# Attention-LSTM step: selection matmul with swapped operands, then a DVE transpose

## The chip, the cores and the metric

The kernel runs on one core of a Trainium2 chip. The metric is the device time of one execution in microseconds, lower is better. The engines are PE (TensorE), DVE (VectorE), ACT (ScalarE), POOL (GpSimd) and SP (SyncE, which issues the DMAs here).

## The reference

A decoder of two layers on 4 sequences of 512 tokens of width 256, all in float32. The part that matters is an LSTM with attention inside every step, so that no step can begin before the one before it has ended:

```python
def attend(h):
    q = h @ Wq.T
    scores = jnp.einsum('bc,bsc->bs', q, context)
    alpha = jax.nn.softmax(scores, axis=-1)
    ctx = jnp.einsum('bs,bsc->bc', alpha, context)
    return jnp.tanh(jnp.concatenate([ctx, h], axis=-1) @ Wout.T + b_out)

def step(carry, x_t):
    h, c, attn = carry
    inp = jnp.concatenate([x_t, attn], axis=-1)
    gates = inp @ W_ih.T + b_ih + h @ W_hh.T + b_hh
    i, f, g, o = jnp.split(gates, 4, axis=-1)
    c = jax.nn.sigmoid(f) * c + jax.nn.sigmoid(i) * jnp.tanh(g)
    h = jax.nn.sigmoid(o) * jnp.tanh(c)
    out = attn_out = attend(h)
    return ((h, c, attn_out), out)
```

This runs over 512 time steps for a batch of 4. Ahead of it stands a linear recurrence, behind it layer norms, a mixture of experts, an RWKV scan, cross attention and a second mixture.

## The kernel before

`attention_lstm_phase` first computes keys, values and the x part of all gates, then runs the 512 steps in a hardware loop whose body holds `UNROLL` = 2 steps. Each engine has a program of its own, written out by hand, and semaphores order them; `wait_ge(name, t + 1)` means "the t-th step of that work is done".

The state is kept in two chunks of 128 hidden features (`KC` = 2). Matmuls are made in sets of four (`QUARTERS`), quarter j writing PSUM partitions 32j and up (`STRIP` = 32), so that the four run side by side in the array.

One step, in the order of PE's queue:

- `scores`: the hidden state `hid` against `keys`, into `part_ps`; DVE takes the maxima, ACT the exponentials into `expo`.
- `turn`, `context` and `hidden_part`: the weights are turned, the values are summed into `ctx_ps`, together with the hidden state's share of the output projection. The batch's rows and their partial sums stand on several partitions of each strip of 32.
- ACT and DVE scale `ctx_ps` into `out_row` (128 x 256). ACT writes columns 0 to 127 (line 847) and 128 to 191 (line 849), DVE columns 192 to 255 (line 932). `out_row_ready[0]` is raised by the first, `out_row_ready[1]` by the other two.
- `select(0)` and `select(1)` (line 742) sum over the partitions that belong to one batch row, with the mask `sel_batch` (128 x 4), and leave the result with features on partitions and batch on columns, in `attn_ps[o]` (128 x 4, in PSUM). They raise `attn_summed[o]`. Between the two stand `half_hid(0, 1)` and `half_hid(1, 1)`, the hidden state's part of the next gates.
- ACT's tanh (line 853) writes `attn[:, o, :]` and raises `attn_ready[o]`.
- `gates`: first `o_gate_x_hid` (x and hidden parts of the o gate, which need no attention), then a wait for `attn_ready[0]`, `half_attn(0, 0)`, a wait for `attn_ready[1]`, `half_attn(1, 0)` (which raises `half_ready[0]`), then the other half, then the o gate's attention part. All of these are recorded at line 668.
- DVE's `turn_half` (line 860) transposes each half of the gates out of PSUM in blocks of 32 x 32, ACT takes their tanh (line 829), and DVE and ACT make the new cell and the new `hid` (lines 865 to 878), which begins the next step.

POOL adds `attn` to the residual (line 947), off to the side. SP loads the x part of a later step (line 647) when `o_gate_x_hid` has read the present one. All of `part_ps` is zeroed once before the loop.

Of the kernel before, what the change touches and what calls it, by code (L numbers as in the profile page):

```python
# [11 lines left out]
ACT = mybir.ActivationFunctionType  # L12
# [3 lines left out]
P = 128  # L16
BATCH, SEQ, DIM = 4, 512, 256
KC = DIM // P
# [4 lines left out]
STRIP = P // QUARTERS  # L23
# [368 lines left out]
def attention_lstm_phase(nc, d, g):  # L392
# [14 lines left out]
    with Scope(nc) as s:  # L407
# [143 lines left out]
        sel_batch = masks[:, SEL:SEL + BATCH]  # L551
# [3 lines left out]
        with Scope(nc) as q:  # L555
            xg = q.sb("lstm_xg", [P, UNROLL, GATE_W])
            attn = q.sb("lstm_attn", [P, KC, SPACE * BATCH])
# [19 lines left out]
            inverse = q.sb("lstm_inverse", [P, 1])  # L577
            factor = q.sb("lstm_factor", [P, 1])
            out_row = q.sb("lstm_out_row", [P, DIM])
            half_ps = [q.ps(f"lstm_half{k}_ps", [P, NB])[:, 0:HALF_W] for k in range(KC)]  # L580
            part_ps = [q.ps(f"lstm_part{n}_ps", [P, NB]) for n in range(PARTS)]
            HALF_P = P // 2
# [3 lines left out]
            ctx_ps = [ctx_bank[n][:, 0:c.stop - c.start] for n, c in enumerate(ctx_cols)]  # L586
            PIECES = len(ctx_cols)
            o_gate_ps = ctx_bank[0][:, P:P + QW]
            attn_ps = [part_ps[o][:, P:P + BATCH] for o in range(KC)]
            score_ps = [part_ps[n][:, 0:P] for n in range(PARTS)]  # L590
            turned_ps = [part_ps[n][:, 2 * P:2 * P + 2 * BATCH] for n in range(PARTS)]
            xg_zeroed = q.sem("lstm_xg_zeroed")
# [25 lines left out]
            ctx_ready = [q.sem(f"lstm_ctx{n}_ready") for n in range(PIECES)]  # L618
            out_row_ready = [q.sem(f"lstm_out_row{o}_ready") for o in range(KC)]
            attn_summed = [q.sem(f"lstm_attn{o}_summed") for o in range(KC)]  # L620
            attn_ready = [q.sem(f"lstm_attn{o}_ready") for o in range(KC)]
            attn_kept = q.sem("lstm_attn_kept")
            block = q.block()

            def by_batch(ap):

                return ap[..., 0:SPACE * BATCH:SPACE]
# [12 lines left out]
            def by_part(ap):  # L640
                return ap.rearrange("p (a c) -> p a c", a=PARTS)
# [19 lines left out]
            def _(pe):  # L661
# [76 lines left out]
                def select(o):  # L738

                    for j in range(QUARTERS):  # L740
                        lo = o * P + j * STRIP
                        mm = pe.matmul(attn_ps[o][j * STRIP:(j + 1) * STRIP, :], out_row[:, lo:lo + STRIP], sel_batch,
                                       start=True, stop=True)
                    mm.then_inc(attn_summed[o], 1)

# [24 lines left out]
                with pe.Fori(0, SEQ // UNROLL) as i:  # L770
                    for u in range(UNROLL):
                        t = i * UNROLL + u
# [42 lines left out]
            @block.scalar  # L815
            def _(act):
                act.wait_ge(zeroed, 1)
                act.activation(tanh_c[:, 0, :], cell[:, 0, GATES - 1, :], ACT.Tanh)
                for o in range(KC):
                    act.sem_inc(attn_ready[o], 1)  # L820
                with act.Fori(0, SEQ // UNROLL) as i:
                    for u in range(UNROLL):
                        t = i * UNROLL + u

                        def half_gates(k):

                            act.wait_ge(half_turned[k], t + 1)
                            turned = gates[:, k, :].rearrange("p (n s) -> p n s", n=GATES - 1)
                            act.activation(cell[:, k, 0:GATES - 1, :], by_batch(turned), ACT.Tanh).then_inc(half_tanh[k], 1)  # L829

                        half_gates(0)
                        act.wait_ge(o_ready, t + 1)
                        act.activation(o_row[:, :], o_gate_ps, ACT.Tanh).then_inc(o_tanh, 1)
                        half_gates(1)
                        for k in range(KC):
                            act.wait_ge(c_ready[k], t + 1)
                            act.activation(tanh_c[:, k, :], cell[:, k, GATES - 1, :], ACT.Tanh, scale=0.5).then_inc(c_tanh[k], 1)
                        for part in range(PARTS):
                            act.wait_ge(max_ready, 2 * t + part + 1)
                            act.activation(expo[:, part, :], score_ps[part], ACT.Exp, bias=neg_max[:, part:part + 1],  # L840
                                           accum_out=total[:, part:part + 1]).then_inc(exp_ready, 1)
                        act.wait_ge(max_all_ready, t + 1)
                        act.activation(by_part(shrink[:, :]), spread_values(spread_max[:, :]), ACT.Exp, scale=-1.0,
                                       bias=neg_max_all[:, :]).then_inc(shrink_ready, 1)
                        act.wait_ge(ctx_ready[0], t + 1)
                        act.wait_ge(factor_ready, t + 1)
                        act.mul(out_row[:, 0:P], ctx_ps[0], factor[:, 0:1]).then_inc(out_row_ready[0], 1)  # L847
                        act.wait_ge(ctx_ready[1], t + 1)
                        act.mul(out_row[:, ctx_cols[1]], ctx_ps[1], factor[:, 0:1]).then_inc(out_row_ready[1], 1)
                        act.wait_ge(attn_kept, t + 1)  # L850
                        for o in range(KC):
                            act.wait_ge(attn_summed[o], t + 1)
                            act.activation(by_batch(attn[:, o, :]), attn_ps[o], ACT.Tanh).then_inc(attn_ready[o], 1)  # L853

            @block.vector
            def _(dve):
# [35 lines left out]
                with dve.Fori(0, SEQ // UNROLL) as i:  # L892
                    for u in range(UNROLL):
                        t = i * UNROLL + u
                        turn_half(t, 0)
                        turn_half(t, 1)
                        cell_products(t, 0)
                        new_cell(t, 0)
                        dve.wait_ge(o_tanh, t + 1)
                        dve.transpose(o_col[:, :, :].rearrange("p k s -> p (k s)"), o_row[:, :]).then_inc(o_turned, 1)  # L900
                        cell_products(t, 1)
                        new_hidden(t, 0)
                        new_cell(t, 1)
                        new_hidden(t, 1)
                        for part in range(PARTS):
                            dve.wait_ge(scores_ready, 2 * t + part + 1)
                            dve.tensor_reduce(neg_max[:, part:part + 1], score_ps[part], AX_X, ALU.max, negate=True)\  # L907
                               .then_inc(max_ready, 1)
                        keep_turned(t, 0)
                        dve.wait_ge(max_ready, 2 * t + 2)  # L910
                        dve.transpose(spread_blocks(spread_max[:, :]), every_row(neg_max[:, :])).then_inc(max_spread, 1)
                        dve.wait_ge(max_spread, t + 1)
                        dve.tensor_reduce(neg_max_all[:, :], spread_values(spread_max[:, :]), AX_XY, ALU.min)\
                           .then_inc(max_all_ready, 1)
                        dve.wait_ge(exp_ready, 2 * t + 2)
                        dve.transpose(spread_blocks(spread_total[:, :]), every_row(total[:, :])).then_inc(total_spread, 1)
                        keep_turned(t, 1)
                        dve.wait_ge(shrink_ready, t + 1)
                        dve.wait_ge(total_spread, t + 1)
                        dve.scalar_tensor_tensor(out=by_part(weighed[:, :]), in0=by_part(shrink[:, :]), scalar=1.0,  # L920
                                                 in1=spread_values(spread_total[:, :]), op0=ALU.mult, op1=ALU.mult,
                                                 accum_out=total_sum[:, :]).then_inc(total_ready, 1)
                        dve.scalar_tensor_tensor(out=own_terms[:, :], in0=shrink[:, :], scalar=1.0, in1=own_part,
                                                 op0=ALU.mult, op1=ALU.mult, accum_out=own_shrink[:, :])
                        dve.wait_ge(total_ready, t + 1)
                        dve.reciprocal(inverse[:, :], total_sum[:, :]).then_inc(inverse_ready, 1)
                        dve.wait_ge(inverse_ready, t + 1)
                        dve.tensor_scalar(factor[:, :], own_shrink[:, :], inverse[:, 0:1], hidden_rows, ALU.mult, ALU.add)\
                           .then_inc(factor_ready, 1)
                        dve.wait_ge(ctx_ready[2], t + 1)  # L930
                        dve.wait_ge(factor_ready, t + 1)
                        dve.tensor_scalar(out_row[:, ctx_cols[2]], ctx_ps[2], factor[:, 0:1], None, ALU.mult)\  # L932
                           .then_inc(out_row_ready[1], 1)
                for k in range(KC):
                    turn_half(SEQ, k)

# [1560 lines left out]
```

## Time and profile before

| | |
|---|---|
| median of 3 runs | 5906.69 us (5905.07 to 5910.4) |
| profiled execution, its own time | 5910.4 us |
| its span, first to last instruction | 5908.6 us |
| PE busy | 5314.3 us, 90% of the span |
| DVE busy | 3430.5 us, 58% |
| ACT busy | 2067.0 us, 35% |
| POOL busy | 351.8 us, 6% |
| mean granted clock of PE | 0.964 |

Busy time is the time covered by an engine's instructions. A float32 matmul is two load records and two matmul records in this trace. PE's matmuls overlap, and the ends of their records are modelled, so starts are the surer numbers. "PEld" rows are PE's loads of the stationary operand, "PE" rows the matmuls; the shape in the middle of such a row is the stationary operand (rows * columns), the next one the moving operand. The timeline merges neighbouring instructions of one kind: the start is that of the first one in the window asked for, the count says how many are in the row.

### The profile page before, as it was taken

To read this page: it belongs to the slowest core of one execution; us is meant where nothing else is said; L and a number is where in the kernel's file an instruction comes from. 1 tells how busy PE (TensorE), PEld (TensorE's weight loads), DVE (VectorE), ACT (ScalarE), POOL (GpSimd) and SP (SyncE) were. 2 spreads that over 40 slices of the span, in tenths; PEclk is the share of its full clock that TensorE was granted. 3 is DMA by queue.
4 is the path that set the end of the run, shared out by engine and by line. 5 is a ranking of instruction groups with operands and counts; after the bars stand their busy time and mean duration, and the time that the engine had idled before them with its cause. 6 is when DMAs were issued, how large, how long until landed. Compare 5 with 4: busy or idle time off the path is not lost. (4 is left out here: it accounts for less than half of the span.)

```text
span 5908.6 us, 383286 instructions
## 1 busy us (share of the span) xinstructions
PE 5314.3 (90%) x171160; PEld 3808.5 (64%) x171160; DVE 3430.5 (58%) x15410; ACT 2067.0 (35%) x7989; POOL 351.8 (6%) x811
## 2 busy tenths in 40 slices
PE   6899999999999999999999999998887879797989
PEld 2477777777777777777777777776634334344433
DVE  4355555545554555555554545554598999999931
ACT  3144444444444444444444444443222122223221
POOL 0000000000000000000000000000111111112100
PEclk8999999999999999999999999999888889898989
DMA  1100000000000000000000000001211101010111
GB/s 71 59 2 2 2 2 2 2 2 2 2 2 2 2 2 2 2 2 2 2 2 2 2 2 2 2 2 42 77 47 38 43 23 50 29 50 29 50 39 53
DMA packets 45131, 111.57 MB, mean 19 GB/s; under 512 B 8160, under 2 KB 10208, under 8 KB 44528
## 3 DMA queue, kind: packets, MB, share of 16 engines
q1 hardware_dynamic: 43600, 109.39, 6.0%
q10 hardware_dynamic: 1440, 1.06, 0.1%
q8 instruction: 46, 0.75, 0.1%
q14 instruction: 45, 0.37, 0.0%
HBM read 99.90 MB, written 10.52 MB: 19 GB/s over the span
## 5 line engine op out<-in xcount | busy, mean ns | idle before, releaser
L709 PE MATMUL lstm_part_ps<-lstm_keys,lstm_hid 128*4 128x128 f32 x32768 | 1025.1, 273 | 206.5 <-DVE lstm_hid L878 206.5
L725 PE MATMUL lstm_ctx_ps<-lstm_values,lstm_alpha 128*4 128x128 f32 (+1 forms) x49152 | 1051.7, 237 | 0.0
L709 PEld LDWEIGHTS lstm_part_ps<-lstm_keys,lstm_hid 128*4 128x4 f32 x32768 | 769.9, 86 | 430.8 <-DVE lstm_hid L878 416.0
L725 PEld LDWEIGHTS lstm_ctx_ps<-lstm_values,lstm_alpha 128*4 128x4 f32 x49152 | 901.6, 86 | 94.0
L907 DVE TENSOR_REDUCE lstm_neg_max<-lstm_part_ps 128x1 f32<-128x128 f32 x1024 | 298.6, 292 | 679.5 <-PE lstm_part_ps L709 679.5
L840 ACT ACTIVATE lstm_expo<-lstm_part_ps,lstm_neg_max 128x128 f32<-128x128 f32 x1024 | 375.9, 367 | 863.2 <-DVE lstm_neg_max L907 863.2
L860 DVE STREAM_TRANSPOSE lstm_gates<-lstm_half_ps 128x96 f32<-128x96 f32 x1026 | 290.6, 283 | 577.5 <-PE lstm_half_ps L668 553.5
L668 PE MATMUL lstm_half_ps<-lstm_w_hid,lstm_hid 128*13 128x96 f32 x16384 | 607.1, 245 | 0.0
L668 PE MATMUL lstm_half_ps<-lstm_w_attn,lstm_attn 128*13 128x96 f32 x16448 | 434.6, 246 | 0.0
L1940 ACT ACTIVATE mix_gated<-mix_gate_ps 115x512 f32<-115x512 f32 (+2 forms) x200 | 112.6, 563 | 778.9 <-PE mix_gate_ps L1668 778.8
L847 ACT ACTIVATE lstm_out_row<-lstm_ctx_ps,lstm_factor 128x128 f32<-128x128 f32 x512 | 188.1, 367 | 543.4 <-PE lstm_ctx_ps L725 543.4
L829 ACT ACTIVATE lstm_cell<-lstm_gates 128x12 f32<-128x12 f32 x1024 | 224.1, 219 | 410.7 <-DVE lstm_gates L860 410.7
L668 PEld LDWEIGHTS lstm_half_ps<-lstm_w_hid,lstm_hid 128*13 128x13 f32 x16384 | 366.8, 94 | 0.0
L1677 PE MATMUL mix_up_ps<-mix_xw,mix_ring 128*115 128x512 f32 (+2 forms) x704 | 322.6, 582 | 47.9 <-DVE mix_weighted L2244 39.2
L1668 PE MATMUL mix_gate_ps<-xT,mix_ring 128*115 128x512 f32 (+3 forms) x800 | 363.6, 578 | 0.0
L1697 PE MATMUL mix_down_ps<-mix_weighted,mix_ring 115*128 115x512 f32 (+3 forms) x800 | 357.7, 570 | 0.8 <-DVE mix_weighted L2244 0.7
L668 PEld LDWEIGHTS lstm_half_ps<-lstm_w_attn,lstm_attn 128*13 128x13 f32 x16448 | 323.5, 94 | 19.3 <-issue 0.2
L947 POOL TENSOR_TENSOR xT<-xT,lstm_attn 128x8 f32 x512 | 104.9, 205 | 3735.5 <-ACT lstm_attn L853 3735.5
L932 DVE TENSOR_SCALAR lstm_out_row<-lstm_ctx_ps,lstm_factor 128x64 f32<-128x64 f32 x512 | 145.5, 284 | 309.3 <-PE lstm_ctx_ps L725 309.3
L668 PE MATMUL lstm_half_ps<-lstm_xg,lstm_masks 128*13 128x96 f32 x8224 | 306.5, 249 | 9.9 <-DMA lstm_xg<-xg_rows 8.7
L2217 DVE TENSOR_TENSOR rw_terms<-rw_state,rw_sc 128x384 f32<-128x384 f32 x512 | 299.2, 584 | 6.7
L734 PEld LDWEIGHTS lstm_part_ps<-lstm_ident,lstm_expo 128*32 128x32 f32 x8192 | 175.5, 109 | 165.1 <-ACT lstm_expo L840 165.1
(324 smaller groups left out, 8320.1 us busy)
## 6 DMA issues: line engine op xcount, KB each, us to landing
mix_ring<-in_sm_chunks SPq DMA_DIRECT2D x120, 358.0 KB, 2.9
mix_ring<-in_mix_chunks SPq DMA_DIRECT2D x80, 384.0 KB, 3.0
lstm_xg<-xg_rows SPq DMA_DIRECT2D x514, 16.0 KB
xg_rows<-lstm_xg_tile SPq DMA_DIRECT2D x16, 512.0 KB, 2.6
ctxT<-in_ctxT SPq DMA_DIRECT2D x1, 2048.0 KB, 14.7
out_xT<-xT SPq DMA_DIRECT2D x4, 512.0 KB, 3.8
xT<-in_xT SPq DMA_DIRECT2D x1, 1536.0 KB, 9.8
lstm_w_x<-in_lstm_w_x SPq DMA_DIRECT2D x1, 1024.0 KB, 7.3
```

The source lines that it names most:

```text
L668: mm = pe.matmul(ps[j * STRIP:j * STRIP + ROWS, :], rows, w[:, j * HID + cols.start:j * HID + cols.stop], start=start, stop=stop)
L709: mm = pe.matmul(part_rows(score_ps[part], b), hid[:, k, lo:lo + SPACE], keys[:, k, b * SRC + c * P:b * SRC + (c + 1) * P], start=(n == 0 ...
L725: mm = pe.matmul(part_rows(ctx_ps[n], b), alpha[:, b, c, SPACE - 1 - c:2 * SPACE - 1 - c], values[:, b * SC + c, ctx_cols[n]], start=(c == ...
L829: act.activation(cell[:, k, 0:GATES - 1, :], by_batch(turned), ACT.Tanh).then_inc(half_tanh[k], 1)
L840: act.activation(expo[:, part, :], score_ps[part], ACT.Exp, bias=neg_max[:, part:part + 1], accum_out=total[:, part:part + 1]).then_inc(ex ...
L847: act.mul(out_row[:, 0:P], ctx_ps[0], factor[:, 0:1]).then_inc(out_row_ready[0], 1)
L860: dve.transpose(gates[:, k, :], half_ps[k]).then_inc(half_turned[k], 1)
L907: dve.tensor_reduce(neg_max[:, part:part + 1], score_ps[part], AX_X, ALU.max, negate=True)\
L1668: mm = pe.matmul(gate_ps[0:m, 0:width], ring[:, at, k * e:k * e + m], token_block(x, i)[:, k, :], start=(k == 0), stop=(k == KC - 1))
L1677: mm = pe.matmul(up_ps[0:m, 0:width], ring[:, at, lo:lo + m], xw[:, k, 0:width] if x.weighted(n) else token_block(x, i)[:, k, :], start=(k ...
L1697: mm = pe.matmul(down_ps[:, o_, 0:width], ring[0:m, gn % RING, lo + o_ * P:lo + (o_ + 1) * P], gw[0:m, gn % 2, 0:width], start=(n == 0), s ...
L2217: dve.tensor_tensor(terms[:, :, :, :], before.unsqueeze(1).to_broadcast([P, 3, HALF, HD]), sc[:, parity, UNIT_KEY:RECV + 1, t, :].unsqueez ...
```

## The change

`select` swaps the roles of its two operands: the mask's 4 columns become the stationary operand, 32 columns of `out_row` the moving one. Its result is then batch on partitions (4 of each strip of 32) and features on 32 columns. DVE transposes that in blocks of 32 x 32 from PSUM into a new SBUF tile `attn_in`, and ACT's tanh reads `attn_in` instead of PSUM. `attn_summed[o]` is now waited for by DVE, and ACT waits for a new semaphore, `attn_turned[o]`. Both transposes stand in DVE's program behind line 932, the last of the step.

```diff
+            attn_in = q.sb("lstm_attn_in", [P, KC, STRIP])
...
-            attn_ps = [part_ps[o][:, P:P + BATCH] for o in range(KC)]
+            attn_ps = [part_ps[o][:, P:P + STRIP] for o in range(KC)]
...
+            attn_turned = [q.sem(f"lstm_attn{o}_turned") for o in range(KC)]
...
                     for j in range(QUARTERS):
                         lo = o * P + j * STRIP
-                        mm = pe.matmul(attn_ps[o][j * STRIP:(j + 1) * STRIP, :], out_row[:, lo:lo + STRIP], sel_batch,
+                        mm = pe.matmul(attn_ps[o][j * STRIP:j * STRIP + BATCH, :], sel_batch, out_row[:, lo:lo + STRIP],
                                        start=True, stop=True)
                     mm.then_inc(attn_summed[o], 1)
...
                         for o in range(KC):
-                            act.wait_ge(attn_summed[o], t + 1)
-                            act.activation(by_batch(attn[:, o, :]), attn_ps[o], ACT.Tanh).then_inc(attn_ready[o], 1)
+                            act.wait_ge(attn_turned[o], t + 1)
+                            act.activation(by_batch(attn[:, o, :]), attn_in[:, o, 0:BATCH], ACT.Tanh).then_inc(attn_ready[o], 1)
...
                         dve.tensor_scalar(out_row[:, ctx_cols[2]], ctx_ps[2], factor[:, 0:1], None, ALU.mult)\
                            .then_inc(out_row_ready[1], 1)
+                        for o in range(KC):
+                            dve.wait_ge(attn_summed[o], t + 1)
+                            dve.transpose(attn_in[:, o, :], attn_ps[o]).then_inc(attn_turned[o], 1)
```

## Rows read from the trace of the kernel before

**Rows 1.** The page, part 1: busy time and share of the span.

```profile
PE 5314.3 (90%) x171160; PEld 3808.5 (64%) x171160; DVE 3430.5 (58%) x15410; ACT 2067.0 (35%) x7989; POOL 351.8 (6%) x811
```

**Rows 2.** Stretches: length, busy time by engine, granted clock, DMA share, GB/s.

```profile
2000.00:3000.00 1000.00, 941.71 (x43253) 772.25 (x43255) 502.51 (x3075) 415.59 (x1872) 27.26 (x133) 1.00 0.01 2
4100.00:5908.00 1808.00, 1509.21 (x4637) 755.43 (x4635) 1403.34 (x3514) 421.89 (x756) 237.48 (x271) 0.90 0.16 47
```

**Rows 3.** Line 853: duration ns (least/median/most), first and last start.

```profile
L853 ACT ACTIVATE lstm_attn<-lstm_part_ps x1024: 177/177/180, 267.0 to 4095.0; 128x4 f32<-128x4 f32 x171
```

**Rows 4.** Timeline of one step's tail: start, us, instruction, idle before and its releaser.

```profile
2505.85 0.17 DVE L884 COPY lstm_alpha<-lstm_part_ps 128x8 f32<-128x8 f32 x1 [0.21 <-PE lstm_part_ps L734]
...
2507.21 0.28 DVE L932 TENSOR_SCALAR lstm_out_row<-lstm_ctx_ps,lstm_factor 128x64 f32<-128x64 f32 x1 [0.60 <-PE lstm_ctx_ps L725]
...
2507.55 0.18 ACT L853 ACTIVATE lstm_attn<-lstm_part_ps 128x4 f32<-128x4 f32 x1 [0.22 <-PE lstm_part_ps L742]
...
2507.91 0.18 ACT L853 ACTIVATE lstm_attn<-lstm_part_ps 128x4 f32<-128x4 f32 x1 [0.18 <-PE lstm_part_ps L742]
...
2508.57 0.61 DVE L860 STREAM_TRANSPOSE lstm_gates<-lstm_half_ps 128x96 f32<-128x96 f32 x2 [1.07 <-PE lstm_half_ps L668]
...
2508.89 0.22 ACT L829 ACTIVATE lstm_cell<-lstm_gates 128x12 f32<-128x12 f32 x1 [0.80 <-DVE lstm_gates L860]
```

**Rows 5.** Timeline in windows of 0.02 us: the attention sums of the next gates.

```profile
2507.93 0.17 PEld L668 LDWEIGHTS lstm_half_ps<-lstm_w_attn,lstm_attn 128*13 128x13 f32 x8
2507.99 0.27 PE L668 MATMUL lstm_half_ps<-lstm_w_attn,lstm_attn 128*13 128x96 f32 x4
...
2508.07 0.49 PE L668 MATMUL lstm_half_ps<-lstm_w_attn,lstm_attn 128*13 128x96 f32 x13
...
2508.14 0.10 PEld L668 LDWEIGHTS lstm_half_ps<-lstm_w_attn,lstm_attn 128*13 128x13 f32 x2
```

**Rows 6.** Timeline in such windows: selection, its neighbours, last matmuls before a reader.

```profile
2507.18 0.16 PEld L742 LDWEIGHTS lstm_part_ps<-lstm_masks,lstm_out_row 128*32 128x32 f32 x8
...
2507.24 0.19 PE L742 MATMUL lstm_part_ps<-lstm_masks,lstm_out_row 128*32 128x4 f32 x4
...
2507.27 0.24 PE L668 MATMUL lstm_half_ps<-lstm_w_hid,lstm_hid 128*13 128x96 f32 x1
...
2507.55 0.11 PEld L742 LDWEIGHTS lstm_part_ps<-lstm_masks,lstm_out_row 128*32 128x32 f32 x2
...
2507.59 0.18 PE L742 MATMUL lstm_part_ps<-lstm_masks,lstm_out_row 128*32 128x4 f32 x3
...
2507.64 0.17 PE L742 MATMUL lstm_part_ps<-lstm_masks,lstm_out_row 128*32 128x4 f32 x1
...
2505.58 0.18 PE L734 MATMUL lstm_part_ps<-lstm_ident,lstm_expo 128*32 128x8 f32 x1
...
2508.25 0.49 PE L668 MATMUL lstm_half_ps<-lstm_w_attn,lstm_attn 128*13 128x96 f32 x12
```

**Rows 7.** Groups by form, 1000 to 4000 us: busy us, mean ns, idle before, releaser.

```profile
L907 DVE TENSOR_REDUCE lstm_neg_max<-lstm_part_ps 128x1 f32<-128x128 f32 x801 | 233.6, 292 | 530.6 <-PE lstm_part_ps L709 530.6
L860 DVE STREAM_TRANSPOSE lstm_gates<-lstm_half_ps 128x96 f32<-128x96 f32 x802 | 227.1, 283 | 448.9 <-PE lstm_half_ps L668 430.1
...
L837 ACT ACTIVATE lstm_tanh_c<-lstm_cell 128x4 f32<-128x4 f32 x802 | 164.8, 206 | 154.5 <-DVE lstm_cell L871 121.0
...
L853 ACT ACTIVATE lstm_attn<-lstm_part_ps 128x4 f32<-128x4 f32 x802 | 142.3, 177 | 159.8 <-PE lstm_part_ps L742 159.8
L884 DVE COPY lstm_alpha<-lstm_part_ps 128x8 f32<-128x8 f32 x802 | 138.3, 172 | 81.9 <-PE lstm_part_ps L734 81.9
...
L900 DVE STREAM_TRANSPOSE lstm_o_col<-lstm_o_row 128x64 f32<-128x64 f32 x401 | 95.0, 237 | 0.0
```

**Rows 8.** Who waited for whom, 1000 to 4000 us: us in total, times, longest.

```profile
POOL xT L947 <- ACT lstm_attn L853: 2920.0, 401, 7.4
...
PE lstm_part_ps L709 <- DVE lstm_hid L878: 162.2, 401, 0.4
```

## The prediction

> **What bounds the kernel now.** I read the page first: PE is the busiest engine, 90% of the span [rows 1], but that is the time covered by overlapping matmuls and says nothing yet about who waits for whom. The table of stretches shows two kernels in one: the recurrence at a granted clock of 1.00, and what follows it at 0.90 [rows 2]. The change touches only the recurrence. Its line 853 appears 1,024 times, from 267.0 to 4095.0 us, which is two for each of 512 steps [rows 3]. From the first to the last are 511 steps and the 0.36 us between the two tanh of one step (2507.55 and 2507.91 [rows 4]), so a step takes (3828.0 - 0.36) / 511 = 7.49 us, and 512 of those are 3,835 us. Whatever the change adds to a step counts 512 times if it lies on the chain from one step to the next, and not at all otherwise.
>
> So the question is one wait. The tail of a step in order of time [rows 4]: DVE scales the last quarter of `out_row` (2507.21 + 0.28 = 2507.49), PE's loads for `select(1)` begin at 2507.55 [rows 6], ACT starts the tanh of chunk 1 at 2507.91 and ends at 2508.09. The close look at PE shows its weight loads for the last attention sums beginning at 2507.93 (chunk 0), and the next batch not before 2508.14, 0.05 after that tanh has ended [rows 5]. That is the wait for `attn_ready[1]`. From there it goes straight on: DVE turns the gates at 2508.57, ACT takes their tanh at 2508.89 [rows 4]. Nothing of the next step's gates is left to do before `attn_ready[1]`: the o gate's x and hidden parts and chunk 0's sums stand ahead of it in PE's queue and are done or under way. PE has almost no hole there either (its matmul rows run on), so the chain and PE's stream are level: something earlier gains little, something later is paid in full.
>
> **The change, term by term, all on that chain.** Each price is a step's, in ns.
>
> 1. The selection matmuls. There are as many as before (4 per `select`, two records each), but the roles are swapped: stationary is now 4 columns of the mask instead of 32 of `out_row`, moving is 32 columns instead of 4. PE does such a set in two rounds of four records. In `select(0)`, which starts on an idle array, the first loads stand at 2507.18, the second round's matmuls at 2507.24 and the following `half_hid` at 2507.27: 0.06 for the first round, 0.03 for the second [rows 6]. I read the longer first round as the 32-column load being waited for. With 4 columns to load it should last as long as its moving columns take. Two rounds of 96 moving columns start 0.08 apart (2507.99, 2508.07 [rows 5]), 0.85 ns a column; 32 columns are 27 ns, no longer than the 0.03 that a round takes now. So `select(0)` loses about 25, and the whole PE stream behind it moves up by that, `select(1)` included: its weights stand loaded from 2507.55 while its first matmul starts at 2507.59, behind the stream [rows 6]. In `select(1)` both rounds stay at 0.03. **-25**; bounds 0 and -50.
>
> 2. From the last selection matmul to its reader. Now it is 2507.64 to 2507.91, 0.27, ACT reading after 4 moving columns. To DVE the trace has 0.27 after 8 columns (2505.58 to 2505.85) and 0.32 after 96 (2508.25 to 2508.57) [rows 4, 6]. For 32 I interpolate to 0.28: **+10**; bounds 0 and +50.
>
> 3. The new DVE transpose, 128x32 out of PSUM. Not in the trace. Transposes cost 283 at 96 columns from PSUM and 237 at 64 from SBUF; DVE reading PSUM costs 172 at 8 columns (copy) and 292 at 128 (reduce), 1.0 ns a column [rows 7]. From 283, 64 columns less: **+219**. Bounds: 172, as for the small copy, and 283, if the width does not matter.
>
> 4. A new hand-over DVE to ACT. L860 ends at 2508.57 + 0.283 = 2508.85, ACT starts at 2508.89 [rows 4, 7]: **+35**.
>
> 5. The tanh now reads SBUF. L853 costs 177 from PSUM; the same size from SBUF (L837) costs 206 [rows 7]: **+29**; bounds 0, if only the operation's size counts, and +29.
>
> Sum: -25 + 10 + 219 + 35 + 29 = +268 ns a step, times 512 = +137 us. At the bounds: -50 + 0 + 172 + 35 + 0 = +157 (80 us) and 0 + 50 + 283 + 35 + 29 = +397 (203 us).
>
> The page "VectorE: DVE Perf Modes" of the Trainium skill, in its section on the TRN2 errata, prices a ScalarE read of SBUF at 224 cycles against 172 from PSUM at 1.2 GHz, 43 ns apart where the rows have 29; and a VectorE read of PSUM at 120 cycles plus one per column at 0.96 GHz, 158 ns for 32 columns where I take 219. By the page's two figures the sum would be +221 ns a step, 113 us. The 8-column copy, 172 ns here against 133 by the page, speaks for the rows. The time would be 6020 us.
>
> The rest is covered. The chunk-0 transpose: DVE is free from 2507.49 and `select(0)` is read by ACT at 2507.55 now, so it runs about 2507.54 to 2507.76, then ACT's tanh to 2508.00; PE takes it at 2508.05 instead of 2507.93, and its sums (eight loads in 0.17 [rows 5]) end long before chunk 1 arrives at 2508.41. It also leaves DVE free before `select(1)` is done (2507.90). Were that cover gone, a second +219 would follow. Nothing queues behind DVE's two new waits but the next step's `turn_half`, which needs the result anyway; behind ACT's waits stands `half_gates`, the same; POOL's add waits 7.28 us a step already (2920.0 over 401 [rows 8]) and is late to nobody, and SP's load of the next x is issued after the o gate's first sums, which don't wait for attention. The unused columns and rows that are turned cost nothing extra beyond the 32.
>
> The profiled execution took 5910.4 us, its span 5908.6; the median of the three runs is 5906.7, 0.06% below. 5906.7 + 137 gives **6043 us**, slower by 2.3%.
>
> **Rivals.**
> - *Dear transpose* (0.16): the transpose has a fixed price near 283, or the hop behind 32 moving columns is like that behind 96. For: no 32-column transpose is shown. 6065 to 6110 us.
> - *Cheap transpose* (0.11): its price is the copy's 172, and the selections save up to 50. 5987 to 6025 us.
> - *Faster* (0.03): the wait for `attn_ready[1]` is not what decides; PE's stream hides transpose and tanh. It decides if PE had at least 0.27 us of work left between the wait for chunk 0 and that for chunk 1. Then only the shorter rounds would show, -25 to -50 ns a step, 5881 to 5894 us. The page "TensorE: Matmul & The Clock Gate" (LDWEIGHTS) says a load costs its columns over 1.2 GHz, 27 ns for 32 and 3 for 4, which is the gain meant here. Against: chunk 0's sums are eight loads in 0.17, and the second batch already stands back to 2508.14 [rows 5].
> - *Nothing to measure* (0.01): half of that hidden; 5895 to 5919.
> - *The clock* (0.02): PE now pauses some 0.2 us more a step; if the granted clock then fell in the recurrence to the 0.90 of the later stretch [rows 2], PE's busy time of 7.05 us a step (942 of 1,000) would stretch by up to 1/0.90, 0.78 us, up to 6440 us. Against: the clock is 1.00 now although PE pauses 0.40 us a step for `hid` (162.2 over 401 [rows 8]), longer than the new pause.
>
> The forecast has 0.67, its own range 6025 to 6065. The range for 8 in 10 takes in half of the dear and part of the cheap one: 6012 to 6090. A change within 0.2% (12 us) can't be told from none here. Slower 0.96, same 0.01, faster 0.03.
>
> **What the changed profile would show.** A new DVE row of 1,024 transposes 128x32, near 219 ns each (term 3); the tanh at 206 (term 5) and waiting for DVE, not PE; the weight loads of `select` shorter than the 0.11 of one now [rows 6], its matmul records not; 0.28 from the last selection matmul to DVE (term 2); a step of 7.76 us; PE waiting some 0.2 us at the first gates of chunk 1; the stretch after the recurrence unchanged. I am wrong if the step grows by less than 0.2 or more than 0.35 us, most likely through the transpose's price, or if PE's busy rows show chunk 1's sums not waiting.

## The result and the profile after

The changed kernel takes 6038.8 us (median of 4 runs, 6036.6 to 6039.16), the kernel before 5905.9 in the same measurement: ratio 1.022, interval 1.0207 to 1.0233. Slower by 132.9 us, or 260 ns for each of the 512 steps. The forecast was 6043.

The stretch of the recurrence and the one behind it [rows 2]:

```profile
2000.00:3000.00 1000.00, 943.93 (x41838) 742.95 (x41834) 541.09 (x3227) 409.54 (x1808) 26.43 (x129) 1.00 0.01 2
...
4230.00:6038.00 1808.00, 1506.96 (x4640) 755.56 (x4640) 1403.68 (x3514) 422.23 (x756) 239.32 (x271) 0.90 0.16 47
```

The second one holds the same work at the same clock: nothing moved behind the recurrence. From the first to the last tanh of `attn` are 3960.3 us now (266.7 to 4227.0) and 3828.0 before [rows 3], 132.3 more, so the recurrence holds the whole loss. In the first, PE's matmul count in 1,000 us has fallen from 43,253 to 41,838, by a factor 0.967, which is a step of 7.49 us become 7.74.

One step's tail in the timeline of the changed kernel, set against [rows 4]; line numbers have moved by 2 to 5:

```profile
2506.84 0.28 DVE L934 TENSOR_SCALAR lstm_out_row<-lstm_ctx_ps,lstm_factor 128x64 f32<-128x64 f32 x1 [0.61 <-PE lstm_ctx_ps L727]
...
2507.12 0.22 DVE L938 STREAM_TRANSPOSE lstm_attn_in<-lstm_part_ps 128x32 f32<-128x32 f32 x1
...
2507.43 0.55 ACT L855 ACTIVATE lstm_attn<-lstm_attn_in 128x4 f32<-128x4 f32 x2 [0.47 <-DVE lstm_attn_in L938]
2507.52 0.22 DVE L938 STREAM_TRANSPOSE lstm_attn_in<-lstm_part_ps 128x32 f32<-128x32 f32 x1 [0.18 <-PE lstm_part_ps L744]
2507.69 0.13 PEld L670 LDWEIGHTS lstm_half_ps<-lstm_w_attn,lstm_attn 128*13 128x13 f32 x8
...
2508.03 0.46 PEld L670 LDWEIGHTS lstm_half_ps<-lstm_w_attn,lstm_attn 128*13 128x13 f32 x24 [0.21 <-ACT lstm_attn L855]
...
2508.46 0.61 DVE L862 STREAM_TRANSPOSE lstm_gates<-lstm_half_ps 128x96 f32<-128x96 f32 x2 [0.72 <-PE lstm_half_ps L670]
```

Count from the start of the last `out_row` piece (2506.84 here, 2507.21 before). The gates' transpose follows after 1.62 us, 1.36 before: 0.26, the whole of the loss. The wait is where it was looked for: PE's weight loads for chunk 1's sums, 0.93 after that start before, stand at 1.19 now, behind 0.21 us in which PE loads nothing and which the trace puts to the tanh of `attn`. Before, that wait was all but invisible, since PE's stream reached the same point at the same time.

Groups by form, 1000 to 4000 us (busy us, mean ns), beside [rows 7]:

```profile
L938 DVE STREAM_TRANSPOSE lstm_attn_in<-lstm_part_ps 128x32 f32<-128x32 f32 x774 | 167.8, 217 | 69.5 <-PE lstm_part_ps L744 69.5
L855 ACT ACTIVATE lstm_attn<-lstm_attn_in 128x4 f32<-128x4 f32 x774 | 161.7, 209 | 230.4 <-DVE lstm_attn_in L938 181.3
```

And from narrow windows of the timeline, as [rows 6], the last selection matmul and the first sums behind `select(0)`:

```profile
2507.25 0.19 PE L744 MATMUL lstm_part_ps<-lstm_out_row,lstm_masks 128*4 128x32 f32 x1
...
2506.87 0.25 PE L670 MATMUL lstm_half_ps<-lstm_w_hid,lstm_hid 128*13 128x96 f32 x2
```

2507.25 to DVE at 2507.52 is 0.27, as it was from the matmul to ACT. And `half_hid` starts 0.03 after the `out_row` piece, against 0.06 before (2507.27 to 2507.21): the PE stream has moved up. At the last matmul of `select(1)` some 0.02 of that is left: it starts 0.41 after the piece, 0.43 before (2507.64 to 2507.21).

### The profile page after: what moved, and what is told of

Read it like the earlier page. It is cut to its first block and busy times, and to the rows that moved or that the text cites. A ratio compares the mean times of both kernels' runs of the same rounds, so it can differ in the third digit from the quotient of the medians.

```text
span 6037.1 us, 384310 instructions
## 1 busy us (share of the span) xinstructions
PE 5442.3 (90%) x171160; PEld 3792.5 (63%) x171160; DVE 3651.2 (60%) x16434; ACT 2098.9 (35%) x7989; POOL 353.7 (6%) x811
## 5 line engine op out<-in xcount | busy, mean ns | idle before, releaser
L670 PE MATMUL lstm_half_ps<-lstm_w_attn,lstm_attn 128*13 128x96 f32 x16448 | 525.8, 248 | 0.0
L670 PEld LDWEIGHTS lstm_half_ps<-lstm_w_attn,lstm_attn 128*13 128x13 f32 x16448 | 300.1, 93 | 155.7 <-ACT lstm_attn L855 107.0
L855 ACT ACTIVATE lstm_attn<-lstm_attn_in 128x4 f32<-128x4 f32 x1024 | 213.9, 209 | 304.8 <-DVE lstm_attn_in L938 239.9
```

The source lines that it names most:

```text
L670: mm = pe.matmul(ps[j * STRIP:j * STRIP + ROWS, :], rows, w[:, j * HID + cols.start:j * HID + cols.stop], start=start, stop=stop)
L855: act.activation(by_batch(attn[:, o, :]), attn_in[:, o, 0:BATCH], ACT.Tanh).then_inc(attn_ready[o], 1)
```

## The experiments

All were timed in five rounds or more against the kernel before on the same chip; "over before" is the median less that of before in the same measurement, and the step is that divided by 512. The changed kernel stands at +132.9 us, +260 ns.

| kernel | us | ratio to before (interval) | over before, us | a step, ns |
|---|---|---|---|---|
| chunk1_only | 6047.4 | 1.0241 (1.0227 to 1.0255) | +142.1 | +278 |
| chunk0_only | 5946.2 | 1.0072 (1.0059 to 1.0086) | +40.8 | +80 |
| wide_mask | 6048.6 | 1.0242 (1.0228 to 1.0256) | +143.3 | +280 |
| psum_dest | 6028.4 | 1.0207 (1.0193 to 1.0221) | +123.1 | +240 |
| copy_instead | 6018.5 | 1.0195 (1.0181 to 1.0209) | +115.8 | +226 |
| chunk0_kept_last | 5913.3 | 1.0017 (1.0008 to 1.0026) | +10.4 | +20 |
| after_kept_last | 6034.7 | 1.0223 (1.0209 to 1.0237) | +131.9 | +258 |
| hid_first | 5891.7 | 0.9982 (0.9973 to 0.9991) | -11.0 | -22 |
| hid_first_48 | 5886.8 | 0.9972 (0.9962 to 0.9982) | -16.1 | -31 |

### Which chunk costs: chunk1_only

```diff
                     for j in range(QUARTERS):
                         lo = o * P + j * STRIP
-                        mm = pe.matmul(attn_ps[o][j * STRIP:j * STRIP + BATCH, :], sel_batch, out_row[:, lo:lo + STRIP],
-                                       start=True, stop=True)
+                        if o == 1:
+                            mm = pe.matmul(attn_ps[o][j * STRIP:j * STRIP + BATCH, :], sel_batch, out_row[:, lo:lo + STRIP],
+                                           start=True, stop=True)
+                        else:
+                            mm = pe.matmul(attn_ps[o][j * STRIP:(j + 1) * STRIP, 0:BATCH], out_row[:, lo:lo + STRIP], sel_batch,
+                                           start=True, stop=True)
...
-                        for o in range(KC):
+                        for o in (1,):
                             dve.wait_ge(attn_summed[o], t + 1)
                             dve.transpose(attn_in[:, o, :], attn_ps[o]).then_inc(attn_turned[o], 1)
```

ACT reads chunk 0 from PSUM as before.

> Only chunk 1 (the one that gates the next step) goes through the swapped selection and the DVE transpose; chunk 0 is selected and read as in the kernel before. Theory A (the chain through chunk 1 sets the step, chunk 0's transpose is covered, and select(0)'s narrower weight load gives 27 ns back): the whole chain cost stays and the 27 ns are gone, so +286 ns a step against before, 146 us, 6052 us: slower than the changed kernel by 13 us. Theory B (both transposes cost, each about half): 5970 to 5975 us. Theory C (the give-back is not select(0)'s): equal to the changed kernel, 6039 us.

Measured 6047.4, +278 ns a step. With one transpose fewer the kernel is not faster but about 9 us slower than the changed one: chunk 0's transpose costs it nothing, and chunk 0's swapped selection gave something back, though less than the 13 us that theory A put on it. The two intervals overlap (1.0227 to 1.0255 against 1.0207 to 1.0233), so that gain rests on the trace of wide_mask, below, as well. Theory B is out by over 70 us.

### The other half: chunk0_only

The same edit with the chunks exchanged: `if o == 0`, `for o in (0,)`.

> Only chunk 0 is transposed; chunk 1 is selected and read as before. Theory A: chunk 0's sums now start at 0.85 us after the last out_row piece instead of 0.72, and chunk 1's must queue behind them on PE and its tanh behind chunk 0's on ACT, so PE's own stream becomes the path: +86 to +100 ns a step, 44 to 51 us, 5950 to 5957 us. The cover that hides it in the changed kernel (chunk 1 being later still) is gone here. Theory B (each transpose costs half): 5970 to 5975 us. If chunk 0 were free in itself: 5892 us, before minus the 27 ns of the narrower load.

Measured 5946.2, +80 ns a step: 4 us under the lower end of theory A's figure, and far from the other two. Chunk 0 is not free in itself; it is free in the changed kernel because chunk 1 is later still. The two halves, 40.8 and 142.1, do not add up to 132.9, as they would if each transpose had a price of its own. In the trace PE's loads of both chunks' sums run on without a hole once chunk 0 is there, and the gates' transpose comes 1.44 us after the `out_row` piece (2535.94):

```profile
2536.22 0.22 DVE L946 STREAM_TRANSPOSE lstm_attn_in<-lstm_part_ps 128x32 f32<-128x32 f32 x1
...
2536.53 0.21 ACT L860 ACTIVATE lstm_attn<-lstm_attn_in 128x4 f32<-128x4 f32 x1 [0.47 <-DVE lstm_attn_in L946]
2536.64 0.16 ACT L863 ACTIVATE lstm_attn<-lstm_part_ps 128x4 f32<-128x4 f32 x1
2536.79 0.62 PEld L670 LDWEIGHTS lstm_half_ps<-lstm_w_attn,lstm_attn 128*13 128x13 f32 x32
...
2537.38 0.28 DVE L870 STREAM_TRANSPOSE lstm_gates<-lstm_half_ps 128x96 f32<-128x96 f32 x1 [0.94 <-PE lstm_half_ps L670]
```

A hole shows here that I had not forecast: the transpose ends at 2536.22 + 0.216 = 2536.44, and the tanh starts only at 2536.53, 0.09 later, where a hand-over, from the end of an instruction on one engine to the start of the one on another that waited for it, takes 0.035 elsewhere (DVE to ACT, term 4 of the prediction). The run chunk0_kept_last, below, goes after it.

### Is it the number of stationary columns: wide_mask

```diff
-MASKS = PLACE + ROWS
+MASKS = STRIP
...
-                        mm = pe.matmul(attn_ps[o][j * STRIP:j * STRIP + BATCH, :], sel_batch, out_row[:, lo:lo + STRIP],
+                        mm = pe.matmul(attn_ps[o][j * STRIP:(j + 1) * STRIP, :], masks[:, SEL:SEL + STRIP], out_row[:, lo:lo + STRIP],
```

> The changed kernel with 32 stationary columns instead of 4: the mask tile is taken with the columns that follow the first 4, whose sums land on rows that nobody reads. Everything else is as in the changed kernel. Theory A (a 32-column load takes some 27 ns and holds up the first round of select(0)): +25 ns a step, 13 us, 6052 us. Rival (the give-back comes from swapping the roles, not from the number of stationary columns): 6039 us, as the changed kernel. The trace should show the first half_hid matmul behind select(0) at 57 ns after the last out_row piece starts instead of 30.

Measured 6048.6, +20 ns a step over the changed kernel where 25 were expected. The trace has the place:

```profile
2595.58 0.16 PEld L744 LDWEIGHTS lstm_part_ps<-lstm_out_row,lstm_masks 128*32 128x32 f32 x8
...
2595.61 0.28 DVE L934 TENSOR_SCALAR lstm_out_row<-lstm_ctx_ps,lstm_factor 128x64 f32<-128x64 f32 x1 [0.60 <-PE lstm_ctx_ps L727]
...
2595.67 0.25 PE L670 MATMUL lstm_half_ps<-lstm_w_hid,lstm_hid 128*13 128x96 f32 x2
```

With 32 stationary columns `half_hid` starts 0.06 after the `out_row` piece again, as before the change, not 0.03. The roles are still swapped here, so it is the width of the load, met on an idle array: a load record of `select` has a median of 108 ns with 32 stationary columns and 84 with 4. By the page "TensorE: Matmul & The Clock Gate" of the Trainium skill (LDWEIGHTS), a load of 32 columns takes an estimated 27 ns and one of 4 columns 3. The trace agrees with the difference: 24 ns between the records.

### Where the tanh's 31 ns are: psum_dest

```diff
-            attn_in = q.sb("lstm_attn_in", [P, KC, STRIP])
...
+            attn_in = [part_ps[o][:, 3 * P:3 * P + STRIP] for o in range(KC)]
...
-                            act.activation(by_batch(attn[:, o, :]), attn_in[:, o, 0:BATCH], ACT.Tanh).then_inc(attn_ready[o], 1)
+                            act.activation(by_batch(attn[:, o, :]), attn_in[o][:, 0:BATCH], ACT.Tanh).then_inc(attn_ready[o], 1)
...
-                            dve.transpose(attn_in[:, o, :], attn_ps[o]).then_inc(attn_turned[o], 1)
+                            dve.transpose(attn_in[o], attn_ps[o]).then_inc(attn_turned[o], 1)
```

> The changed kernel with the transposed tile in PSUM instead of SBUF, so that ACT's tanh reads PSUM again. Theory A (the tanh costs 31 ns more only because its source is SBUF): tanh 177 ns again, -31 ns a step, 16 us, 6023 us, if the transpose costs the same writing PSUM. Rival 1: DVE pays for writing PSUM what ACT saves: about 6039 us, with a transpose of 240 ns or more. Rival 2: the 31 ns belong to the wait on DVE and not to the source: tanh stays 208 ns, 6039 us.

Measured 6028.4: between theory A and rival 1, and the trace says why (groups by form):

```profile
L938 DVE STREAM_TRANSPOSE lstm_part_ps<-lstm_part_ps 128x32 f32<-128x32 f32 x776 | 179.7, 232 | 64.1 <-PE lstm_part_ps L744 64.1
...
L855 ACT ACTIVATE lstm_attn<-lstm_part_ps 128x4 f32<-128x4 f32 x776 | 137.6, 177 | 249.4 <-DVE lstm_part_ps L938 249.4
```

The tanh is at 177 ns again, so its source was the cause. The transpose pays 15 ns for writing PSUM (232 against 217). 15 - 32 = -17 ns a step; the times say 132.9 - 123.1 = 9.8 us, 19 ns. The intervals of the two ratios overlap a little, so the reading rests on the rows, and on the length of the recurrence in the two traces: from the first to the last start of line 934 3951.1 us here and 3960.0 in the changed kernel, 8.9 us or 17 ns a step.

### Any instruction in that place: copy_instead

Selection as before the change (line 742 of the kernel before), and

```diff
-                            dve.transpose(attn_in[:, o, :], attn_ps[o]).then_inc(attn_turned[o], 1)
+                            dve.tensor_copy(attn_in[:, o, 0:BATCH], attn_ps[o][:, 0:BATCH]).then_inc(attn_turned[o], 1)
```

> The selection matmuls as before (32 stationary, 4 moving columns), DVE copies the 128x4 result from PSUM to SBUF in place of the transpose, and ACT's tanh reads that. Theory A (each engine between the selection and the tanh costs its own duration plus a hand-over, one to one): from the last selection matmul to DVE 265 ns, copy 168, hand-over 34, tanh 208, 50 to PE: +228 ns a step against before, 117 us, 6023 us. Rival (what costs is the transpose itself or the swapped matmul, a small copy hides in PE's stream): below 5950 us.

Measured 6018.5, +226 ns a step where +228 was worked out. The copy took 162 ns (168 expected), everything else as said within some 4 ns. So a mere copy of 128 x 4 in that place costs 115.8 us, where the whole change costs 132.9. The 34 ns a step between the two kernels are the transpose, 55 ns dearer than the copy (217 against 162), less what the swapped selection gives back. That the values are transposed is the small part; a further engine in the chain is the large one.

### The hole ahead of chunk 0's tanh: chunk0_kept_last and after_kept_last

```diff
-                        act.wait_ge(attn_kept, t + 1)
                         for o in range(KC):
...
                                 act.wait_ge(attn_turned[o], t + 1)
+                                act.wait_ge(attn_kept, t + 1)
                                 act.activation(by_batch(attn[:, o, :]), attn_in[:, o, 0:BATCH], ACT.Tanh).then_inc(attn_ready[o], 1)
```

`attn_kept` is ACT's wait for POOL and long satisfied. The edit stands on top of chunk0_only's, in its branch for chunk 0; in after_kept_last the changed kernel has the same for `o == 0`.

> chunk0_only, with ACT's wait for POOL (attn_kept, long satisfied) moved from ahead of chunk 0's wait for DVE to behind it. In the traces the second of two waits ahead of one ACT instruction stands as an instruction of its own, released by DVE 33 ns after the transpose ends, and the tanh starts 61 ns after that. Theory: chunk 0's tanh starts 61 ns earlier, and as chunk 0 sets the time in chunk0_only, -61 to -63 ns a step, 31 to 32 us less than chunk0_only's 5946: about 5915 us. Rival: the 94 ns from DVE's end to ACT are DVE's (a transpose issued right behind another DVE instruction is done later than its record says): 5946 us, unchanged.

> The changed kernel with the same move of the wait. Theory A (in the changed kernel chunk 0 is covered, chunk 1 alone sets the time): chunk 0's tanh starts 61 ns earlier and the time stays at 6039 us, within 0.1%. Rival (chunk 0's lateness counts too): 31 us less, 6008 us.

chunk0_kept_last measured 5913.3, 30.4 us less over before than chunk0_only, 59 ns a step (some 54 by the traces: from the first to the last start of line 942 are 3868.4 us in chunk0_only and 3840.8 here). after_kept_last measured +131.9 us, the changed kernel +132.9: no change. Both as the theory had it. In the changed kernel's own trace the extra instruction has a row, by line, and so it has in the kernel before:

```profile
L854 ACTq EVENT_SEMAPHORE  x512: 17/17/17, 266.7 to 4226.6; - x171
...
L852 ACTq EVENT_SEMAPHORE  x512: 17/17/17, 266.9 to 4094.6; - x171
```

The first stands for `wait_ge(attn_turned[0])`, the second of two waits ahead of one instruction; the second, of the kernel before, for `wait_ge(attn_summed[0])` in the same place. There too chunk 0's tanh is late: it starts 0.30 after the last matmul of its selection, chunk 1's 0.27. In after_kept_last's timeline the transpose ends at 2589.65 + 0.217 = 2589.87 and the tanh of chunk 0 follows at once:

```profile
2589.90 0.21 ACT L856 ACTIVATE lstm_attn<-lstm_attn_in 128x4 f32<-128x4 f32 x1 [0.40 <-DVE lstm_attn_in L939]
2590.30 0.21 ACT L856 ACTIVATE lstm_attn<-lstm_attn_in 128x4 f32<-128x4 f32 x1 [0.19 <-DVE lstm_attn_in L939]
```

The page "Perfetto Trace Analysis" of the Trainium skill (Identifying Dependency Chains) says that an instruction that waits on several engines may have an EventSemaphore instruction put in ahead of it for the further conditions. The trace agrees: ACT waits here for POOL and for DVE. It also gives the price: when the late wait is the one in that instruction, the work behind it starts some 60 ns later. The pair also shows chunk 0's cover directly: the same 60 ns earlier are worth some 30 us where chunk 0 sets the time, and nothing that shows where chunk 1 does.

### A faster kernel: hid_first and hid_first_48

Both start from the kernel before.

```diff
+                        half_hid(0, 1)
                         pe.wait_ge(out_row_ready[0], t + 1)
                         select(0)
-                        half_hid(0, 1)
                         half_hid(1, 1)
```

and, for the second, also

```diff
-            HALF_P = P // 2
+            HALF_P = P // 2 + P // 8
```

> The kernel before with PE's queue in another order: the hidden sums half_hid(0, 1) ahead of the wait for out_row and of select(0), instead of behind it. Theory A (PE's stream and the chain through chunk 1 are level, and select(1) starts behind PE's stream, not at once when out_row is ready): select(1)'s matmuls run up to 20 ns earlier, then the hand-over from DVE gates them; -18 to -20 ns a step, 9 to 10 us, 5896 us. Chunk 0 comes some 0.1 us later and has 0.2 us of room. Rival 1: no change, 5906 us, as the 32-column load then stands in the open in select(1). Rival 2: chunk 0's delay shows: slower than 5906 us.

> hid_first with the last piece of out_row 48 columns wide instead of 64 (ACT's second piece 80 instead of 64). DVE's scaling should cost 268 ns instead of 284 and out_row be ready 16 ns earlier; PE has a pause of some 40 to 60 ns ahead of select(1) in hid_first. Theory: -16 ns a step, 8 us, 5884 us. Rival: PE's stream ahead of it (more rounds of another width in the context sums) or ACT's longer piece takes it back: 5892 us or more.

hid_first measured 5891.7 against 5902.8, -22 ns a step, hid_first_48 5886.8, -31 ns. The order of PE's queue is worth 11 us: the sums that need nothing fill the pause ahead of `out_row`, and the 32-column load of `select(0)` runs behind them instead of in the open. That of `select(1)` now stands in the open, as rival 1 had it: the two rounds from its first to its last matmul start take 0.07 (2505.23 to 2505.30) where they took 0.05. The last matmul is 0.02 earlier all the same, 0.41 after the `out_row` piece (2504.89) instead of 0.43.

Chunk 1's tanh comes 0.05 earlier, at 0.65 instead of 0.70. That is more than the step gained, so the chain through chunk 1 is no longer level with PE's stream: the tanh ends at 2505.54 + 0.18 = 2505.72 and its loads begin at 2505.77, 0.05 later as before, but the first matmul behind them starts at 2505.81, 0.04 after its load (before 0.01, 2508.14 to 2508.15):

```profile
2505.54 0.18 ACT L853 ACTIVATE lstm_attn<-lstm_part_ps 128x4 f32<-128x4 f32 x1
...
2505.77 0.10 PEld L668 LDWEIGHTS lstm_half_ps<-lstm_w_attn,lstm_attn 128*13 128x13 f32 x2
...
2505.81 0.43 PE L668 MATMUL lstm_half_ps<-lstm_w_attn,lstm_attn 128*13 128x96 f32 x12
```

From `select(1)` on PE's stream decides, and what starts that stream is DVE's piece of `out_row`. hid_first_48 shows the second half: DVE's narrower piece took 268 ns instead of 284. By the medians 5.0 of the expected 8 us came. In the two traces the recurrence, from the first to the last start of line 932, is 8.4 us shorter (3806.9 against 3815.3), so the step gained what was expected; the stretches ahead of it and behind it, which the edit does not touch, took 4.4 us more in that execution, and their length differs by such amounts among the other traces as well.

## Why the prediction was right

Measured 6038.8 for 6043, within the forecast's own range of 6025 to 6065. Step by step:

- **The wait that decides** (`attn_ready[1]`, level with PE's stream): right. PE loads nothing for 0.21 us ahead of chunk 1's sums, where some 0.2 was named, and chunk1_only, chunk0_only and after_kept_last separate the chunks.
- **Term 1, selection, -25**: near. `half_hid` stands 0.03 after the `out_row` piece instead of 0.06, but at the last selection matmul, which is what the chain waits for, 22 ns of it are left (0.41 instead of 0.43; mean of the steps from 1000 to 4000 us); wide_mask's time says 20. Its cause, the load's width, holds. `select(1)` kept its rounds of 0.03. The matmul records, forecast not to get shorter, got longer, from a median of 173 ns to 193.
- **Term 2, last selection matmul to its reader, +10**: mis-sized, the one term that missed. It stayed at 0.27. The interpolation between 8 and 96 columns was not borne out at 32.
- **Term 3, the transpose, +219**: 217. One ns a column from the reads of PSUM, taken off the wide transpose, came out: 66 ns less for 64 columns less. By the table in the Trainium skill's "VectorE: DVE Perf Modes" (section on the TRN2 errata) an estimate is 158, and the trace does not agree.
- **Term 4, hand-over, +35**: it holds. The second transpose ends at 2507.52 + 0.217 = 2507.74, and the row of two tanh ends at 2507.43 + 0.55 = 2507.98; less 0.209 the second one starts at 2507.77, 0.03 later.
- **Term 5, tanh from SBUF, +29**: 32 (209 against 177), and psum_dest shows that the source is the cause. The estimate of 43 from the same page of the Trainium skill is too much here.
- Summed with these: -22 + 0 + 217 + 34 + 32 = 261 ns, 134 us, against 132.9 measured. The prediction's sum was 268 ns. The 7 between are term 2's 10 and 3 from terms 3 and 4, less 6 by which terms 1 and 5 fell short: part of term 2's error was made up by smaller ones the other way. (5906.7 + 137 is 6043.7; the prediction writes 6043.)
- **Cover for chunk 0**: the end of that reckoning came out (PE takes it 0.85 after the `out_row` piece, forecast 0.84), but by two errors that cancelled, and the agreement is luck. The transpose ran at 0.28, right behind line 934, not at 0.33, and the tanh came 0.09 after it, not 0.035, for the second wait ahead of it. The prediction took the 0.33 from ACT's start at 2507.55, which stands behind such a second wait itself, and left the gain of term 1 out of it.
- **The rivals**: dear and cheap transpose fell with the 217 ns; the clock stayed at 1.00 in the recurrence; nothing of the kind "hidden in PE's stream" is left, as even the 162 ns copy shows in full.

## What to carry to other kernels

In a recurrence whose steps are chained through small operations, a further engine between a matmul and its reader costs its whole duration plus a hand-over where that reader sets the step: here a 128 x 4 copy, with the tanh made dearer by its new source, cost 115.8 us. Before swapping matmul operands to save a weight load, see what undoing the other layout costs and whether the load is in the open at all; a change of PE's order can hide it for nothing. And look at what is level with the chain: an operation is covered only as long as something else is later.

## What the runs showed of the hardware

- Two waits ahead of one ACT instruction: the second one in the program stands as an instruction of its own (17 ns, in the kernel before, the changed one and after_kept_last), and the work starts some 60 ns after its release (0.53 to 0.59 behind the `out_row` piece in the changed kernel). With the late wait first and the long-satisfied one second, the start follows the release directly (0.03 after the transpose's end instead of 0.09), 59 ns a step by the times where it is on the path, 54 by the traces.
- A DVE transpose of 128 x 32 float32 from PSUM takes 217 ns into SBUF and 232 into PSUM, a copy of 128 x 4 162; a tanh of 128 x 4 takes 177 ns from PSUM and 209 from SBUF.
- In hid_first the last selection matmul stands at 2505.30 and ACT's tanh at 2505.54, 0.24, against 0.27 before, with the same shapes. In hid_first PE had paused ahead of that set, in the kernel before it had not. The semaphore events in the traces divide it: ACT starts 23 ns after `attn_summed[1]` is raised in both, and the event comes 217 ns after the matmul's recorded start in hid_first and 245 in the kernel before. So the hand-over is not the shorter one. Whether the recorded starts behind a full stream are early, or the matmul takes longer there, stays open.
